# Attention plus feed-forward on eight cores: fewer identity products in the prologue, loads reordered and cut in pieces, and a new order list

**Profile.** How to read it: one execution, slowest core, us unless ns; L and a number is a source line. 1 busy time by engine, 2 the same in 40 slices (tenths; PEclk the granted TensorE clock), 3 DMA queues, 4 the chain that set the end, 5 groups by cost and what they waited for, 6 DMA issues and landing times.

```text
span 412.4 us, 8971 instructions; the slowest of 8 cores (409.1 to 412.4 us)
## 1 busy us (share of the span) xinstructions
PE 394.3 (96%) x3159; PEld 149.3 (36%) x3159; DVE 353.9 (86%) x785; ACT 354.2 (86%) x413; POOL 221.7 (54%) x298
## 2 busy tenths in 40 slices
PE   7689999999999999999999999999999999999996
PEld 7466633323323223222342333222323334422352
DVE  5878899999999999999989789989999989887733
ACT  2767768889999999999879999999999988898761
POOL 8543671369874773986504047673289604077220
PEclk9799999999999999999999999999999999999999
DMA  6643262221423214113322431141333213500002
GB/s 183 204 122 79 54 141 42 66 55 18 102 66 62 79 31 99 36 33 82 65 73 44 104 86 28 20 110 31 85 56 81 40 39 43 120 3 18 0 3 102
DMA packets 24119, 27.91 MB, mean 68 GB/s; under 512 B 5910, under 2 KB 16794, under 8 KB 24074
## 3 DMA queue, kind: packets, MB, share of 16 engines
q1 hardware_dynamic: 24074, 27.34, 28.8%
HBM read 18.72 MB, written 1.20 MB: 48 GB/s over the span
## 4 chain that ended last, share of the span: by engine, by line
PE 72%; DVE 9%; ACT 5%; issue 4%; DMA 4%; SPq 3%; POOL 1%; DVEq 0%; ACTq 0%; POOLq 0%
PE ps L723 24%; PE ps L660 14%; PE ps L681 12%; PE ps L609 4%; DVE peaks L1165 3%; ACT exps L933 3%; PE ps L637 3%; DMA x_in<-in_x 3%; PE ps L792 2%; PE ps L812 2%; PE ps L793 2%; PE ps L776 2%; PE ps L735 1%; DMA k_stack<-k_part 1%; SPq L417 1%
## 5 line engine op out<-in xcount | busy, mean ns | idle before, releaser
L933 ACT ACTIVATE exps<-ps 128x1024 f32<-128x1024 f32 x256 | 248.9, 1029 | 15.1 <-PE ps L681 11.6
L1165 DVE TENSOR_REDUCE peaks<-ps 128x1 f32<-128x512 f32 x368 | 234.7, 684 | 24.2 <-PE ps L660 21.6
L723 PE MATMUL ps<-exps,v_ones 128*32 128x512 f32 x1024 | 135.7, 604 | 0.1
L660 PE MATMUL ps<-k_stack,q_stack 48*128 48x512 f16 x472 | 114.8, 381 | 2.0 <-DVE peaks L1153 0.6
L681 PE MATMUL ps<-q_stack,k_stack 50*128 50x512 f16 x512 | 106.8, 383 | 3.0 <-ACT exps L933 0.8
L660 PEld LDWEIGHTS ps<-k_stack,q_stack 48*128 48x128 f16 x472 | 32.3, 93 | 80.4 <-DVE peaks L1165 44.6
L681 PEld LDWEIGHTS ps<-q_stack,k_stack 50*128 50x128 f16 x512 | 25.4, 93 | 69.7 <-ACT exps L933 52.2
L1420 POOL TENSOR_SCALAR peak_rest<-peak 128x4 f32<-128x4 f32 x32 | 7.1, 223 | 75.2 <-DVE peak L1170 66.1
L1153 DVE CUSTOM_DVE_ANT_0 ps<-ps,bias_max 128x512 f32<-128x512 f32 x64 | 42.9, 713 | 2.6 <-PE ps L660 2.2
L723 PEld LDWEIGHTS ps<-exps,v_ones 128*32 128x32 f32 x1024 | 20.7, 108 | 39.9 <-issue 36.7
L1306 POOL TENSOR_TENSOR early<-early,zero_col 128x512 f16<-128x512 f32 x16 | 16.7, 1041 | 20.2 <-DVE x_in L1190 14.8
(11 more groups left out here) (181 smaller groups left out, 523.8 us busy)
## 6 DMA issues: line engine op xcount, KB each, us to landing
bias_max<-bias_dram SPq DMA_DIRECT2D x16, 640.0 KB, 5.1
bias_exp<-bias_dram SPq DMA_DIRECT2D x32, 80.0 KB, 3.0
x_in<-in_x SPq DMA_DIRECT2D x4, 512.0 KB, 9.0
q_stack<-q_part SPq DMA_DIRECT2D x30, 64.0 KB, 2.3
k_stack<-k_part SPq DMA_DIRECT2D x30, 64.0 KB, 2.3
k_stack<-k_part SPq DMA_DIRECT2D x34, 32.0 KB, 2.0
q_stack<-q_part SPq DMA_DIRECT2D x34, 32.0 KB, 2.0
hid_parts<-in_w2t SPq DMA_DIRECT2D x1, 1024.0 KB, 13.7
```

Source lines behind the costliest of these rows:

```text
L660: pe.matmul(ps[:, max_slot(place), :], q_stack[rows, n % SLOTS, queries], k_stack[rows, n % SLOTS, pair * CHUNK:(pair + 1) * CHUNK], start ...
L723: last = pe.matmul(ps[g * VCOLS:(g + 1) * VCOLS, ATT_BANK, :], v_ones[:, key_tile, n, :], exps[:, tile % RING, :], start=quad == 0, stop=q ...
L933: act.activation(exps[:, at:at + len(tiles), :], ps[:, bank:bank + len(tiles), :], ACT.Exp, scale=scale_of_exps).then_inc(ring_taken, 1)
L1165: dve.tensor_reduce(into, src, AX.X, ALU.max).then_inc(unit_done, 1)
```

**Starting point.**

| What | Value |
|---|---|
| time, median of 3 (lowest, highest) | 413.4 us (413.39, 413.62) |
| the profiled execution's own time, and its span | 414.21 us, 412.4 us |
| PE (TensorE matmul) busy | 394.3 us, 96% |
| DVE (VectorE) busy | 353.9 us, 86% |
| ACT (ScalarE) busy | 354.2 us, 86% |
| POOL (GpSimd) busy | 221.7 us, 54% |
| PE busy from 120 to 380 us | 254.89 of 260 us |
| bias_max loads (640 KB each), issue to landing | 16 loads, 5.1 us |
| weights of v (256 KB), issue to landing | 10.6 us |

**Task.**

```python
xn = layernorm(x)                                  # x: 4 x 2048 x 256, float32
q, k, v = heads(xn @ Wq + bq), heads(xn @ Wk + bk), heads(xn @ Wv + bv)   # 16 heads of 16
energy = q @ k.T + bias_table[clip(i - j + N - 1, 0, 498)]                # for each head
att = softmax(energy / (sqrt(256) * clip(temperature, 0.1, 10))) @ v
h = gelu(xn @ binarize(w1).T + b1)                 # hidden 1024
out = x + (att @ Wp + bp) + (h @ binarize(w2).T + b2)
```

**Patch.** The eight identity products ahead of the turns of the third and fourth chunk of x, and the twelve ahead of the first projections, are removed. The weights of v are loaded after the last chunk of x. The late constants are loaded by six separate steps of the list instead of one. The bias used by the row maxima is loaded by halves, each with its own semaphore and its own wait. The order list is new throughout (14 rows of letters in both; three are shown of each).

```diff
--- before.py
+++ after.py
@@ -83,7 +83,7 @@
 EARLY = [("k", 0), ("q", 0), ("k", 2), ("k", 1), ("k", 3), ("q", 1)]
 FIRST_OF = (0, 0, 1, 2, 3, 4)
 WARMING, WARMING_AFTER = 8, 13
-WARM_TURN, WARM_PROJECT = 1, 2
+WARM_TURN = 1
 FIRST_LOADS = [2 * sum(1 + (EARLY[i][0] == "q") for i in range(len(EARLY)) if FIRST_OF[i] == f) for f in range(5)]
 
 LATE = [("k", c) for c in range(CHUNKS)] + [("q", c) for c in range(QCHUNKS)]
@@ -94,20 +94,20 @@
 
 
 ORDER = """
-MB0rU81Wn2Mnt7nnrtWtnGtnonMit3r4tjztniWpjnwteeiip5Gjjw6enenEtMEtrnfWtntFieKefjinjFnEpenfutetwttqEifF
-ijvjqmmmqse%FeemEmfmeEfqvvmmmFvFvmmvqvmmmqgvZv#%QmmvksmmvvmmTvvmmmRvvmmmgllmmmllmmmXmAm&kXmllmmXPTmm
-XmAmmXXmPmmX#XmmmllmkmXPmmXmAXmmXPT%mXmmAmXmalmmlmmXPkXm#mmllmmXdmPmmXmcXPXmmXPXmmHammHmmPN&TmXmkdXm
...
+MB0r81W2M7nnnUrtGotnWnttt3Mnipujnrwtt4ijnte5GpieWijnwnneEzje6fZtnMttEptifeeiFjrEjFKWqfeFqentntntqnwE
+tvfFiijjsmmmeemmE%feemmEfqFvQFvmmsm%vqvmmvmqmmvvmmkR&mv#vmmvgvTmmRvvmmmvvgmmmXl%lmRmA%mmXlmmlmXmPkm#
+XmmAmXmXmPTmXRR%mXmmlmmllmkmlmXmPmRXmmAXmmAmXmcXmP%XmamllXmmPTmXm#mlmlm&mmkXPmmXmXdPTXmXmmPmaXdmHmkN
...
 """
 def unit_of(u):
 
@@ -139,7 +139,7 @@
     "y": [("y", f, t, part) for f in range(QCHUNKS) for t in range(TPC) for part in range(2)],
     "b": [("base", f) for f in range(QCHUNKS)],
     "#": [("stack", n) for n in range(1, HEADS)],
-    "%": [("bias", n) for n in range(HEADS)],
+    "%": [("bias", n, half) for n in range(HEADS) for half in range(2)],
     "&": [("bias16", n) for n in range(HEADS)],
     "s": [("signs", w) for w in range(2)],
     "g": [("magnitudes", w) for w in range(2)],
@@ -175,7 +175,7 @@
     "o": [("ones_beside_v",)],
     "K": [("store_bias",)],
     "Q": [("store_bias16",)],
-    "R": [("load_rows",)],
+    "R": [("load_rows", piece) for piece in range(6)],
     "u": [("load_w1",)],
     "U": [("load_w2",)],
     "O": [("o_turn", 0, 0), ("o_turn", 1, 0), ("o_turn", 1, 1), ("o_turn", 0, 1)],
@@ -438,8 +438,8 @@
             sp.dma_start(w_qkv[:, 0], weight(wq)).then_inc(w_loaded[1], 16)
             load_x(CHUNK_ORDER[1])
             load_x(CHUNK_ORDER[2])
+            load_x(CHUNK_ORDER[3])
             sp.dma_start(w_qkv[:, 2], weight(wv)).then_inc(wv_loaded, 16)
-            load_x(CHUNK_ORDER[3])
 
             def load_w1():
                 sp.dma_start(w1_raw, weight(w1t)).then_inc(w1_loaded, 16)
@@ -470,16 +470,16 @@
                     load_rows(rise_stack[:, i % 2, :], HALF * (1 - half), rise_part[ch:ch + HDIM, half, :, :],
                               HIGH_AT["k"], rise_loaded[i % 2])
 
-            def load_bias(n):
+            def load_bias(n, half):
 
                 if n == 0:
                     sp.wait_ge(bias_stored, 16)
                 else:
-                    last_near = 3 * TPC + 1 if n == 1 else 2 * TPC + 3
+                    last_near = (3 * TPC + 1 if half else TPC * 2 + 1) if n == 1 else 2 * TPC + 2 + half
                     sp.wait_ge(unit_done, MAX_DONE[QCHUNKS * UNITS * (n - 1) + last_near])
-                near = bias32_dram[n]
-                sp.dma_start(bias_max[:], bass.AP(tensor=near.tensor, offset=near.offset,
-                                                         ap=[[1, P], [TAB, 2], [1, WIDE]])).then_inc(bias_loaded[n % 2], 16)
+                near = bias32_dram[n, half]
+                sp.dma_start(bias_max[:, half], bass.AP(tensor=near.tensor, offset=near.offset,
+                                                        ap=[[1, P], [1, WIDE]])).then_inc(bias_loaded[half], 16)
 
             def load_bias16(n):
 
@@ -512,20 +512,26 @@
                 sp.wait_ge(bias_made, 2)
                 sp.dma_start(bias16_dram.rearrange("h (o a) w -> h o a w", o=2), bias16).then_inc(bias16_stored, 16)
 
-            def load_all_rows():
+            def load_row(piece):
 
                 sp.wait_ge(part_ok, len(EARLY))
-                sp.dma_start(bv_col[:, :], bv.rearrange("(k p) -> p k", p=P),
-                             allow_slow_non_contiguous=True).then_inc(rows_loaded, 16)
-                sp.dma_start(b2_row[:, :], row_on_all(b2)).then_inc(rows_loaded, 16)
-                sp.dma_start(wproj[:], weight(wp)).then_inc(rows_loaded, 16)
-                sp.dma_start(bp_row, row_on_all(bp)).then_inc(rows_loaded, 16)
-                sp.dma_start(b1_col[:, :], b1.rearrange("(m p) -> p m", p=P),
-                             allow_slow_non_contiguous=True).then_inc(rows_loaded, 16)
-                sp.wait_ge(last_cleared, 1)
-                for g in range(P // VCOLS):
-                    sp.dma_start(w_last[g * VCOLS:g * VCOLS + HDIM, 0:EMB],
-                                 wp[EMB - HDIM:EMB, :]).then_inc(last_loaded, 16)
+                if piece == 0:
+                    sp.dma_start(bv_col[:, :], bv.rearrange("(k p) -> p k", p=P),
+                                 allow_slow_non_contiguous=True).then_inc(rows_loaded, 16)
+                elif piece == 1:
+                    sp.dma_start(b2_row[:, :], row_on_all(b2)).then_inc(rows_loaded, 16)
+                elif piece == 2:
+                    sp.dma_start(wproj[:], weight(wp)).then_inc(rows_loaded, 16)
+                elif piece == 3:
+                    sp.dma_start(bp_row, row_on_all(bp)).then_inc(rows_loaded, 16)
+                elif piece == 4:
+                    sp.dma_start(b1_col[:, :], b1.rearrange("(m p) -> p m", p=P),
+                                 allow_slow_non_contiguous=True).then_inc(rows_loaded, 16)
+                else:
+                    sp.wait_ge(last_cleared, 1)
+                    for g in range(P // VCOLS):
+                        sp.dma_start(w_last[g * VCOLS:g * VCOLS + HDIM, 0:EMB],
+                                     wp[EMB - HDIM:EMB, :]).then_inc(last_loaded, 16)
 
             for kind, args in STEPS:
                 if kind == "load_first":
@@ -539,7 +545,7 @@
                 elif kind == "store_bias16":
                     store_bias16(*args)
                 elif kind == "load_rows":
-                    load_all_rows()
+                    load_row(*args)
                 elif kind == "stack":
                     load_stack(*args)
                 elif kind == "rise_load":
@@ -570,7 +576,7 @@
                     pe.wait_ge(factors_ok, 1)
                 if i >= 2 and t == 0:
                     pe.wait_ge(xt_low_ok, KT * i)
-                for _ in range(WARM_TURN):
+                for _ in range(WARM_TURN if i < 2 else 0):
                     pe.matmul(ps[:, X_BANKS[i], t * P:(t + 1) * P], ident[:, :], ident[:, :], start=True, stop=True)
                 pe.wait_ge(xn_ok, TPC * i + t + 1)
                 for k in range(KT):
@@ -614,8 +620,6 @@
                 what, c = EARLY[i]
                 if k == 0:
                     at_least(pe, prep_taken, i - 2)
-                    for _ in range(WARM_PROJECT):
-                        pe.matmul(ps[:, PREP_BANKS[i % 3], 0:P], ident[:, :], ident[:, :], start=True, stop=True)
                     pe.wait_ge(w_split, SPLIT_ORDER.index(what) + 1)
                     pe.wait_ge(xt_low_ok, KT * (CHUNK_ORDER.index(c) + 1))
                 last = project_qk(PREP_BANKS[i % 3], what, c, 0, (k,))
@@ -1146,7 +1150,7 @@
                 into = peaks[:, h % 2, s, 2 * pair + half:2 * pair + half + 1]
                 if c == 0 and s < 2 and pair == 1:
 
-                    dve.wait_ge(bias_loaded[n % 2], 16 * (n // 2 + 1))
+                    dve.wait_ge(bias_loaded[half], 16 * (n + 1))
                     top = P * s + CHUNK - 1
                     stop = top - CHUNK
                     near = bias_max[:, half, top:(stop if stop >= 0 else None):-1]
```

More of the change, by code:

```diff
@@ new lines @@
+XmmAmXmXmPTmXRR%mXmmlmmllmkmlmXmPmRXmmAXmmAmXmcXmP%XmamllXmmPTmXm#mlmlm&mmkXPmmXmXdPTXmXmmPmaXdmHmkN
+%NmHmmPmmXmXNSmNmNXPTXmmmXPXhmmX%mPamXXhmmhPhXNmdmmNHHmmmXPmXmkm&PhmmXPNTamXNmmXPmhX%mmXmNXkd#mmXhPh
+XmmmX&PTXmmXSVmXhmXmPamXmmXPk%m#mXmDPmmXmXhPdmDVmmXPTXhmmXmXmmH&mamHmDmVdmkPmmPmXXm%mPTSDmXmmhPmmahX
+Xm%PmXmmdXPXmmVk#mXPXNmNmXNmPmaXXNmmPThXmXmmmNkHHmmP%mdmXDmN&mPmXm%mXSmXPTNamXmmXPkmXmmXPmNmdXmXhPTD
+mmmXPmmaXXmPmmX#m%XmhXmhmXdhSXmkmXmmXPTXmN%NmXmPXmmDmPmahmhDhXmhkVPXmm&mXPhhXmmXPTdmXmmXPXmmm#ayyk%X
@@ new lines @@
+mX&mmmdXPTXmVXmmPDmmXmPXmmXmPmmaXXmPmm%XSkyy#XmmmXPXmmXPTXmmmDPXm%mdmakyyDmVmXmmXPXmmmXPXmmXmPXmmdX%
+PTmXmkmHHHSa#HmXmPmmmyyXmmdhmDPDh&mXmmPXmmPT%khaXm%mXmPhTDhmXmmXmmXPdhXmmVmXPhXkmmXhmPmhaXXmmPXmmmHH
+mmPS&m#VmXXPm%mmdXPhmaXmkXOTDmmmXXmmhXmmDPTXmmm%XPXmVXmmdPXmmXhmPakmXm&HmmH%mmPSTXmXmmPmXh%mmXPdhXmm
+mkXPaXm#hmXPmmXmXmPhXhmmmXP&DmmXdPTSaXmXmPXmkmmXPXmmXhPdTX#mDmkmPmamXXmPm%mXdmXShbXmmXhPXmmmXPTDmDmm
+PmaXX%mmPmmX&mXkPmmXmXdPmXmPTmahXhmmkXPmmXmhX#PdmmXX%mmP&TXXmmPmXmOSaXmXhmPXmmmXPmkmXyy%dXmmmXPm#mXy
@@ L111 @@
+yXmmyyTmmX%XmPmma%XXmmPdXk&mmmXPXmmXmPmmXXPTXammSyyXmdmmXPXmmkXPmXmPTmXmXmPmmaXXmmPbmdmXXPmXmmkPXmmX
+PTaSmdXXmPmmXPmmXXPmm&XPamXmmXdPmmXmXkSXPTPPOJaXXJdSJXXJOJXXJJXXPPPPadJ
 """
```

**Estimate beforehand.** TensorE was taken to bound the kernel after the prologue. Removed products on the chain give 0.9 plus about 1.5, together 2.4 us, loads about zero, list either way about 1.5 us: 411.2 us, range 409.0 to 413.7.

**After the run.** Run time went down by 1.1%.

The changed kernel took 408.71 us (median; 408.05 to 409.13) against 413.39 us before: ratio 0.9891, 95% interval 0.9878 to 0.9905, so 1.1% or 4.5 us faster by the ratio. The profiled execution took 409.13 us and has a span of 407.3 us. Ratios and their intervals are worked out from single executions, without the few in which the cores of one die were granted a lower clock and took longer, so they need not equal the quotient of two medians.

The account below looks back on a forecast made before the run.

Parts of the forecast that it names:

- The direction: Whole kernel: faster by over 0.2% at chance 0.65, within 0.2% at 0.15, slower at 0.20.
- TensorE bounds the kernel behind the prologue: After the prologue: TensorE sets the time, busy 96% of the span against 86% for VectorE and for ScalarE.
- The products on the chain are worth 2.4 us and come through nearly whole: After 30 us: four x turns (0.9 us) and three projection pairs (about 1.5 us) removed, reaching the end nearly whole.
- The new list gives or takes 1.5 us: Whole span: the new order shifts the interleaving and can give or take about 1.5 us.
- The loads are worth nothing: Later v weights, still ahead of use near 21 us, put at zero; constants in pieces and halved bias loads near zero.
- The clock: Prologue: the lower granted clock may take back a few tenths of a microsecond.
- its way to 415 us: From 22 to 32 us: more idling, lower clock, some 8 us taking up to twice as long, plus list waits; slower 0.20.

**Why the prediction had the direction, but not for its reason, and missed the size.**

**The cause.** The gain is the order list's: the new order of the steps saves waits of TensorE. With the 20 identity products put back, the changed kernel still took 408.99 us, ratio 0.9883 (0.9857 to 0.9909) to the kernel before: 4.8 us. In these two kernels TensorE's idle time over the span fell from 17.1 to 12.5 us (medians of eight cores), which is 4.6 us. It fell by 0.6 us from 20 to 40 us, by 1.4 us from 80 to 160 us and by 2.1 us from 160 to 380 us: many waits of some tenths, spread over the rounds. TensorE's waits from 80 to 380 us on core 0 (line that waited and what it waited for: us in total, times, longest), before and then with the new list and the products put back:

```profile
PE ps L742 <- POOL peak_parts L1422: 0.9, 1, 0.9
PE ps L681 <- ACT exps L933: 0.8, 3, 0.3
PE ps L660 <- DVE peaks L1153: 0.6, 1, 0.6
PE ps L660 <- DMA k_stack<-k_part: 0.6, 1, 0.6
PE ps L681 <- ACT xt_low L943: 0.3, 1, 0.3
PE ps L681 <- DVE peaks L1165: 0.3, 1, 0.3
PE ps L660 <- DVE peaks L1165: 0.3, 1, 0.3
PE ps L776 <- ACT exps L933: 0.2, 1, 0.2
PE ps L660 <- DVE peaks L1161: 0.2, 1, 0.2
PE ps L723 <- ACT early L949: 0.2, 1, 0.2
```

```profile
PE ps L687 <- ACT xt_high L949: 0.8, 2, 0.5
PE ps L714 <- ACT exps L939: 0.3, 1, 0.3
PE ps L687 <- ACT exps L939: 0.2, 1, 0.2
PE ps L714 <- issue: 0.2, 1, 0.2
```

Twelve waits of 4.4 us, behind all three other engines and a transfer, became five of 1.5 us; none behind VectorE, GpSimd or a transfer is left.

**The direction.** It was right by luck. The prediction had it from the identity products and gave the list no sign; the products, taken out of the new list, gave nothing that can be measured.

**TensorE bounds the kernel behind the prologue.** That held. Its busy share is 96% before and after, and what the list saved of its idle time is what the time fell by.

**The products on the chain are worth 2.4 us and come through nearly whole.** This step failed. The prediction took the identity products that stand on the chain of waits (the chain of work that ended last) as time to be won: 0.9 us ahead of the x turns and 1.5 us ahead of the projections. One of the three pairs in these 1.5 us ran at 26.7 us, before the 30 us up to which it had said that they give nothing; without it the sum is 2.0 us. Taken out with the old list they gave 1.2 us (0.6 to 1.8); taken out with the new list they gave nothing that can be measured (0.3 us the other way, give or take 1.2). VectorE was close behind: with the products out, TensorE's idle time from 20 to 40 us rose from 1.2 to 4.0 us with the old list and from 0.6 to 3.1 us with the new one, most of it waiting for VectorE to make the low parts of x and of the weights (of the waits that end in this stretch on core 0, 3.1 of 4.5 us with the old list, the rest for ScalarE, and 2.9 of 3.1 us with the new one). A product on the chain is worth only its lead over the next engine.

**The new list gives or takes 1.5 us.** This term was mis-sized, and it is the one that carried the outcome: it gave 4.8 us (3.8 to 5.9). The number was no reading of the profile. The profile had the bound: TensorE was idle for 5.8 us from 80 to 380 us (2.0 + 3.8), which is the most that a new order could win there; the new list took 3.5 us of it.

**The loads are worth nothing.** (They are the weights of v behind x, the constants in pieces and the bias in halves.) For the old list this held: all code changes with the old list took ratio 0.9964 against 0.9972 for the products alone. Nor did the halves have a wait to save: in the kernel before the trace shows VectorE waiting for a load of the bias on no core. In the new list one core paid for a late constant. On the slowest core the transfer for the hidden layer's bias was issued at 63.8 us and took 7.0 us to land, where on the slowest core of the kernel before it was issued at 54.9 us, landed in 7.1 us, and TensorE was busy for 19.94 of the 20 us from 60 to 80 us. TensorE then waited (timeline of the changed kernel, core 7):

```profile
72.22 1.53 PE L771 MATMUL ps<-wproj,bv_wide 128*128 128x256 f32 x4 [1.52 <-POOL bv_wide L1475]
```

From 72.2 to 75.0 us the granted clock of this core was 0.60, so the four products of this line took 1.53 us, where the other seven cores took 1.10. On another core the same transfer landed in 4.0 us and the wait wasn't there. The weights of v, put at zero as well, were late on one core of the new list with the products put back: they landed 13.3 us after their issue, and VectorE waited 1.8 us for them and TensorE 1.9 us for VectorE. So the loads are not free in the new list, though no run took these costs away by itself.

**The clock.** The prediction let a lower clock in the prologue take back a few tenths, and its way to 415 us was that without identity products TensorE would be granted the lower clock. Five of eight cores of the changed kernel show a granted clock below 1.00 somewhere from 10 to 30 us, down to 0.66 on core 1, and four of eight did before; the level of 1.00 is 2.4 GHz. With the products put back into the new list none did. But other kernels break the pattern: with the products in and the old order up to about 140 us six of eight cores did, and with the products out and the old list two of eight. Over all eleven kernels, one execution each, it was 11 of 32 cores with the products and 22 of 56 without them, so these traces don't show that the products hold the clock up. Nor is the clock needed to explain the missing gain: cores 0 and 2 show 1.00 in every stretch from 0 to 380 us both with and without the products in the new list, and their spans without them are shorter by only 0.5 and 1.0 us. The clock does fall behind a wait: on core 6 of the changed kernel TensorE waited 2.0 us for VectorE, did nothing from 24 to 25 us, and its granted clock went from 1.00 before 26 us to 0.50, which is 1.2 GHz, from 27 us on. The Trainium skill, "TensorE: Matmul & The Clock Gate", Part 1, says that activity releases the throttle and that an idle array falls back to 1.2 GHz; the trace of core 6 agrees, while on core 0 TensorE did nothing from 25 to 26 us and the clock stayed at 1.00.

**What stays open.** Four lists joined near 80 us, with the products out, took ratios of 0.9954 to 1.0011. Three had waits at or near the joint that the pure lists don't have, up to 2.2 us behind GpSimd. The fourth, the new order up to 78 us and the old one behind it, had none: its 0.9954 (0.9937 to 0.9971) against 0.9964 for the old list throughout leaves the first 78 us some tenths of a per cent at most, and from it to the changed kernel the new order behind 78 us is worth 0.63%, 2.6 us. With the products in and the joint at about 140 us, the first part alone gave 0.35% and the second alone 0.48%. The new list was never run without the new loads, so what the two do only together stays open. Which single moves of letters make the gain wasn't tried.

**What to carry to other kernels.**

Where one list orders every engine's work and one engine is 96% busy, read the gain of a new order from that engine's idle time, stage by stage, before looking at anything else; it bounds what the order can give. Don't count filler work as time to be won because it stands on the chain of waits: ask how far behind the next engine is. When several things change with a new order, test them by putting the small ones back into the new order, as mixed orders bring waits of their own at the joint.

**What the runs showed of the hardware that was not expected.**

A 4 KB transfer of a bias in scattered pieces took between 2.9 and 8.7 us to land over the cores of the eleven kernels that ran, often longer than the 320 KB bias loads (3.7 us, median). The second chunk of x took between 5.8 us (a core of the kernel before) and 9.1 us (a core of the changed kernel) to land, and TensorE's idle time in the first 20 us ran from 3.3 to 6.4 us over the cores of the kernel before. That is more than the 1.2 us that the identity products gave with the old list, so the prologue is read here by medians over the eight cores.
